# Twelve of 49 destination tiles of a graph convolution summed by edge: rows of h gathered by an indirect transfer and added by one-hot products

## The diff under test

The last 12 destination tiles no longer get counts. The projected h is also stored to HBM. For each of the 12 tiles, 36 chunks of 128 edges are fetched as rows of 2 KB by an indirect transfer that GpSimd issues, into a ring of four; VectorE makes a 128 x 128 one-hot of each chunk's destinations, and TensorE adds one-hot times rows into a bank of its own, begun with the tile's own h. The chunks (12 a step) stand between the count products of the other 37 tiles. The tail's buffers are single instead of double, and the loops are unrolled. In the input stage the second tile of each pair is normalised on ScalarE. The edge stage, which finds where the 12 tiles' edges begin, is left out of the diff below.

```diff
+CHUNKS = 36
+NG = 12
+GSTEPS = 3
+NN = NT - NG
+GROWS = 4
+GONES = 6
+KW = -(-NN // WIN)
...
+def store_h(sp, b, m, s):
+    n = tiles_of(b)
+    sp.wait_ge(s.split, 2 * b + n)
+    sp.dma_start(row_tiles(m.hrows, b), m.h[:, 2 * b:2 * b + n, :, :].rearrange("p t a d -> p t (a d)").bitcast(F32)).then_inc(m.h_kept, 16)
...
+                pool.iota(tile_i[:], pattern=[[P, NG]], base=NN * P, channel_multiplier=0).then_inc(s_tile, 1)
                 for b in range(NB):
                     pool.wait_ge(s_rstd, b + 1)
-                    for t in range(tiles_of(b)):
-                        last = pool.tensor_scalar(xs[b % RING][:, t, :], xs[b % RING][:, t, :], mv[b % 3][:, t, 0:1], rstd[b % 3][:, t:t + 1],
-                                                  ALU.subtract, ALU.mult)
-                    last.then_inc(s_xn, 1)
+                    pool.tensor_scalar(xs[b % RING][:, 0, :], xs[b % RING][:, 0, :], mv[b % 3][:, 0, 0:1], rstd[b % 3][:, 0:1],
+                                       ALU.subtract, ALU.mult).then_inc(s_xn, 1)
+                    if b < NG:
+                        pool.indirect_dma_start(out=codes[:, b, :], out_offset=None, in_=edges,
+                                                in_offset=bass.IndirectOffsetOnAxis(ap=m.gather_at[:, b:b + 1], axis=0)).then_inc(s_codes, 16)
...
+                        dve.wait_ge(s_tile, 1)
+                        dve.wait_ge(s_codes, 16 * NG)
+                        edge.later(dve.tensor_scalar(m.edge_src[:], codes[:], (1 << CODE) - 1, None, ALU.bitwise_and))
+                        edge.later(dve.tensor_copy(tile_f[:], tile_i[:]))
+                        edge(dve.tensor_scalar(dst_i[:], codes[:], CODE, None, ALU.arith_shift_right))
+                        edge.later(dve.tensor_tensor(m.edge_dst[:], dst_i[:], tile_f[:].unsqueeze(2).to_broadcast([P, NG, CHUNKS]), ALU.subtract))
...
+                    if 1 <= b <= NB and tiles_of(b - 1) == 2:
+                        a = b - 1
+                        act.wait_ge(s_shift, a + 1)
+                        act.activation(xs[a % RING][:, 1, :], xs[a % RING][:, 1, :], ACT.Identity, bias=shift[a % 3][:],
+                                       scale=rstd[a % 3][:, 1:2]).then_inc(s_xna, 1)
...
+def stream_low(act, t, m, s):
+    if t >= NN:
+        act.wait_ge(s.chunk, CHUNKS * (t - NN + 1))
+    else:
+        act.wait_ge(s.sum, t + 1)
+    wait(act, s.z, s.place[t])
+    act.activation(s.low_t[:], bank_of(t, s)[:, D:2 * D], ACT.Copy, scale=m.dis[:, t:t + 1]).then_inc(s.low, 1)
+def stream_add(dve, t, m, s):
+    dve.wait_ge(s.low, s.place[t] + 1)
+    wait(dve, s.tr, s.place[t])
+    dve.scalar_tensor_tensor(out=s.z_t[:], in0=bank_of(t, s)[:, 0:D], scalar=m.dis[:, t:t + 1], in1=s.low_t[:],
+                             op0=ALU.mult, op1=ALU.add).then_inc(s.z, 1)
...
+def edge_tail(t):
+    return NN + t // GSTEPS - 1 if t % GSTEPS == 0 and 0 < t <= NG * GSTEPS else None
...
+def gather_load(pool, n, m, g, s):
+    k, c = divmod(n, CHUNKS)
+    wait(pool, s.chunk, n - GROWS + 1)
+    pool.indirect_dma_start(out=g.rows[n % GROWS][:], out_offset=None, in_=m.hrows,
+                            in_offset=bass.IndirectOffsetOnAxis(ap=m.edge_src[:, k, c:c + 1], axis=0)).then_inc(g.rows_in[n % GROWS], 16)
+def gather_onehot(dve, n, m, g, s):
+    k, c = divmod(n, CHUNKS)
+    wait(dve, s.chunk, n - GONES + 1)
+    dve.tensor_scalar(g.one[n % GONES][:], m.iota16[:], m.edge_dst[:, k, c:c + 1], None, ALU.is_equal).then_inc(g.hot, 1)
+def gather_sum(pe, n, m, g, s):
+    k, c = divmod(n, CHUNKS)
+    if c == 0:
+        pe.wait_ge(g.ident_set, 1)
+        wait(pe, s.z, s.place[NN + k - 1] + 1 if k else 0)
+        pe.matmul(s.edge_ps[:], g.ident[:], m.h[:, NN + k, :, :].rearrange("p a d -> p (a d)"), start=True, stop=False)
+    pe.wait_ge(g.hot, n + 1)
+    pe.wait_ge(g.rows_in[n % GROWS], 16 * (n // GROWS + 1))
+    pe.matmul(s.edge_ps[:], g.one[n % GONES][:], g.rows[n % GROWS][:].bitcast(F32R), start=False, stop=(c == CHUNKS - 1)).then_inc(s.chunk, 1)
+def chunks_at(t, place, places):
+    if t >= NG * GSTEPS:
+        return ()
+    p = places[min(t % GSTEPS, 1)]
+    first = t * (CHUNKS // GSTEPS) + sum(p[:place])
+    return range(first, first + p[place])
...
+    PLACES = ((0, 0, 2, 2, 2, 2, 2, 2), (1, 2, 1, 2, 1, 2, 1, 2))
...
                                 for h in range(first, end):
-                                    last = pe.matmul(s.sum_ps[1 - r][:], counts[1 - r][:, h, :], m.h[:, h, :, :].rearrange("p a d -> p (a d)"),
+                                    last = pe.matmul(sum_ps[b % 2][:], counts[b % 2][:, h, :], m.h[:, h, :, :].rearrange("p a d -> p (a d)"),
                                                      start=(h == 0), stop=(h == NT - 1))
                                 if end == NT:
                                     last.then_inc(s.sum, 1)
+                            for n in chunks_at(t, q, PLACES):
+                                gather_sum(pe, n, m, g, s)
+                            if q == 2 and k is not None:
+                                stream_transpose(pe, k, m, s)
+                            if q == 6 and a >= 0:
+                                stream_transpose(pe, a, m, s)
...
                 pool.dma_start(m.acc[NPAD:MOE, :].rearrange("(t p) d -> p t d", p=P),
                                zero[:].unsqueeze(1).to_broadcast([P, (MOE - NPAD) // P, D])).then_inc(s_zeroed, 16)
+                with when(pool, m, GOOD):
+                    pool.wait_ge(m.h_kept, 16 * NB)
+                    for n in range(NG * CHUNKS):
+                        gather_load(pool, n, m, g, s)
                 pool.wait_ge(s_zeroed, 16)
...
                 for t in range(2, NT):
                     load(t)
+                    if t >= 8 and t % 2 == 0:
+                        store_h(sp, (t - 8) // 2, m, s)
+                for b in range((NT - 1 - 8) // 2 + 1, NB):
+                    store_h(sp, b, m, s)
...
+                sp.wait_ge(m.h_kept, 16 * NB)
...
+            @block.gpsimd
+            def _(pool):
+                with when(pool, m, GOOD):
+                    pool.wait_ge(m.h_kept, 16 * NB)
+                    for n in range(NG * CHUNKS):
+                        gather_load(pool, n, m, g, s)
             @block.vector
             def _(dve):
                 with when(dve, m, GOOD):
+                    dve.tensor_copy(g.ident[:], m.ident[:]).then_inc(g.ident_set, 1)
+                    widen(dve, 0, 0, HALF, s_v)
+                    widen(dve, 0, HALF, SPLIT, s_v)
+                    for t in range(NN + 1):
+                        k = edge_tail(t)
+                        for q in range(8):
+                            if q == 0 and k is not None:
+                                stream_add(dve, k, m, s)
+                            if q == 3 and k is not None:
+                                stream_stats(dve, k, m, s)
+                            if q == 4 and t >= 1:
+                                stream_add(dve, t - 1, m, s)
+                            for n in chunks_at(t, q, PLACES):
+                                gather_onehot(dve, n, m, g, s)
+                            if q in (2, 4) and t + 1 < NN:
+                                first = (q - 2) // 2 * HALF
+                                widen(dve, t + 1, first, first + HALF, s_v)
+                            if q == 7 and t >= 1:
+                                stream_stats(dve, t - 1, m, s)
...
             @block.tensor
             def _(pe):
                 with when(pe, m, GOOD):
+                    for t in range(NN + 1):
+                        k = edge_tail(t)
+                        for q in range(8):
+                            first, end = q * 6, (q + 1) * 6 if q < 7 else NT
+                            if t < NN:
+                                if q == 0:
+                                    pe.wait_ge(s_v, 2 * (t + 1))
+                                    wait(pe, s.z, s.place[t - 2] + 1 if t >= 2 else 0)
+                                if q == SPLIT // 6:
+                                    pe.wait_ge(s_a, t + 1)
+                                for h in range(first, end):
+                                    last = pe.matmul(sum_ps[t % 2][:], counts[t % 2][:, h, :], m.h[:, h, :, :].rearrange("p a d -> p (a d)"),
+                                                     start=(h == 0), stop=(h == NT - 1))
+                                if end == NT:
+                                    last.then_inc(s.sum, 1)
+                            for n in chunks_at(t, q, PLACES):
+                                gather_sum(pe, n, m, g, s)
+                            if q == 1 and k is not None:
+                                stream_transpose(pe, k, m, s)
+                            if q == 5 and t >= 1:
+                                stream_transpose(pe, t - 1, m, s)
...
```

(139 more changed lines are left out.)

216 lines of the change are left out of this document (126 added, 90 removed).

## The program it belongs to

```python
def _gcn_norm(row, col, n):
    deg = segment_sum(ones, col, num_segments=n)
    dis = where(deg > 0, rsqrt(deg), 0.0)
    return dis[row] * dis[col]
def _gcn_conv(z, W, b, row, col, n):
    norm = _gcn_norm(row, col, n)
    h = z @ W
    msg = h[row] * norm[:, None]
    return segment_sum(msg, col, num_segments=n) + b
z = _gcn_conv(_layernorm(x), W0, b0, row, col, n)   # row, col with loops added once more
z = _batchnorm(relu(z), g0, bt0)
z = _gcn_conv(z, W1, b1, row, col, n)
x = x + _batchnorm(relu(z), g1, bt1)
...
```

## Baseline

| | before |
|---|---|
| median of 3 runs | 2338.2 us (2336.71 to 2339.41) |
| profiled execution | 2336.8 us, span 2334.8 us |
| mean granted TensorE clock | 0.945 of full speed |
| busy: PE, weight load, DVE, ACT, POOL | 2008.8, 1553.6, 1205.3, 1076.2, 479.4 us |
| 400 to 1000 us (build, then project): PE, DVE, ACT, POOL busy | 574.4, 410.9, 426.6, 0 us |
| 1000 to 1160 us (product): PE, DVE, ACT, POOL busy | 160.0, 41.4, 44.6, 0 us |
| zeroing transfer at the head of the build, on GpSimd's queue | 6784 KB, 22.6 us to landing |
| counts loaded in the product, one tile | 784 KB, 4.4 us to landing |

### Its profile

One profiled execution on the slowest core, in us unless ns is written; L12 is line 12 of the kernel. 1 busy time (PEld: TensorE's weight loads), 2 busy tenths in 40 slices (PEclk: granted clock), 3 DMA queues, 4 the chain that ended last, 5 costly groups with the idle time before them and its releaser, 6 DMA issues. The chain is left out here.

```text
span 2334.8 us, 38181 instructions
## 1 busy us (share of the span) xinstructions
PE 2008.8 (86%) x11502; PEld 1553.6 (67%) x11502; DVE 1205.3 (52%) x2929; ACT 1076.2 (46%) x1754; POOL 479.4 (21%) x411
## 2 busy tenths in 40 slices
PE   1689999999999998799999999965527999999950
PEld 1467777777777776678888888854425666666630
DVE  6676777676777774622222222224473444444448
ACT  0357777777777775722223222214412333333324
POOL 5650000000000000000000000003323666666634
PEclk9989999999999999899999999987858999999985
DMA  3332111111111111422222222218583444444458
GB/s 97 82 126 85 64 62 64 55 59 62 64 64 50 64 62 67 128 94 88 85 80 80 80 80 83 86 50 293 166 204 106 65 64 66 66 66 64 65 112 254
DMA packets 135580, 213.39 MB, mean 91 GB/s; under 512 B 19551, under 2 KB 112093, under 8 KB 135349
## 3 DMA queue, kind: packets, MB, share of 16 engines
q1 hardware_dynamic: 105980, 160.25, 21.1%
q0 software_dynamic: 25056, 40.61, 9.9%
q10 hardware_dynamic: 4440, 11.31, 1.4%
HBM read 124.33 MB, written 94.22 MB: 94 GB/s over the span
## 5 line engine op out<-in xcount | busy, mean ns | idle before, releaser
L683 PE MATMUL sum_ps_b<-h,counts 128*128 128x512 f32 x2401 | 654.1, 408 | 0.0
L1166 PE MATMUL sum_ps_p<-h,wide 128*128 128x512 f32 x2401 | 559.2, 393 | 8.6 <-DVE wide L1100 8.6
L1166 PEld LDWEIGHTS sum_ps_p<-h,wide 128*128 128x128 f32 x2401 | 448.8, 189 | 100.9 <-DVE wide L1100 9.0
L683 PEld LDWEIGHTS sum_ps_b<-h,counts 128*128 128x128 f32 x2401 | 423.8, 189 | 71.9
L706 ACT ACTIVATE counts<-group_ps 128x784 fp32r<-128x784 f32 x392 | 323.9, 826 | 202.2 <-PE group_ps L674 202.1
L1248 POOL MEMSET gate_w_sb<- 128x256 f32 x1 | 0.3, 307 | 1405.2 <-POOLq L332 1405.2
L636 DVE TENSOR_TENSOR lo_onehot<-iota,loT 128x1024 bf16<-128x1024 f16 x392 | 267.5, 682 | 0.0
L674 PEld LDWEIGHTS group_ps<-key_onehot,lo_onehot 128*128 128x128 bf16 x3136 | 177.0, 116 | 101.0 <-issue 83.4
L674 PE MATMUL group_ps<-key_onehot,lo_onehot 128*128 128x98 bf16 x3136 | 227.6, 215 | 5.8 <-DVE lo_onehot L636 5.8
L1729 PEld LDWEIGHTS ye_ps<-ew,hidT 128*128 128x128 f32 x912 | 168.6, 190 | 78.5 <-issue 60.8
L630 DVE TENSOR_TENSOR key_onehot<-key_table,keyT 128x784 bf16<-128x784 f16 x392 | 218.0, 556 | 3.3 <-PE group_ps L674 2.3
(11 more groups left out here) (244 smaller groups left out, 2063.1 us busy)
## 6 DMA issues: line engine op xcount, KB each, us to landing
counts<-count_bytes SPq DMA_DIRECT2D x49, 784.0 KB, 3.3
bytes_in<-counts SPq DMA_DIRECT2D x49, 784.0 KB, 4.4
y_parts<-moe_sums SPq DMA_DIRECT2D x48, 256.0 KB, 3.5
ew<-in_L_ffn_w ACTq DMA_DIRECT2D x2, 4096.0 KB, 30.2
ew<-in_L_ffn_w SPq DMA_DIRECT2D x4, 2048.0 KB, 17.6
moe_sums<-zero_row POOLq DMA_DIRECT2D x1, 6784.0 KB, 22.6
z_t<-zt_b SPq DMA_DIRECT2D x49, 128.0 KB, 1.7
zt_in<-z_t SPq DMA_DIRECT2D x49, 128.0 KB, 2.2
```

The costliest lines, as they stand in the source:

```text
L683: last = pe.matmul(s.sum_ps[1 - r][:], counts[1 - r][:, h, :], m.h[:, h, :, :].rearrange("p a d -> p (a d)"), start=(h == 0), stop=(h == N ...
L1166: last = pe.matmul(s.sum_ps[r][:], counts[r][:, h, :], m.h[:, h, :, :].rearrange("p a d -> p (a d)"), start=(h == 0), stop=(h == NT - 1))
```

## Expected

TensorE was taken to bound the build and GpSimd's gather issues the product. Build -50, product +22, normalisation -10 and storing h +8 sum to -30 us: predicted 2308 us, range 2230 to 2430.

## On the chip

Slower: a run takes 9.6% more time than it did.

The kernel after takes 2563.0 us (2561.46 to 2565.46) against 2338.8 us, the median of four runs of the kernel before: ratio 1.0961, interval 1.0942 to 1.098. It is slower by 224 us. The span of its profiled execution is 2562.1 us.

The account below looks back on a forecast made before the run.

Parts of the forecast that it names:

- the pace of a gather: Product: one gather issued on GpSimd follows another every 1.25 us, so twelve take 15.0 us a step.
- the wait behind the zeroing transfer: Build: it starts late as gathers queue behind the 22.6 us zeroing transfer, some 15 us.
- gain of 50 us forecast: Build: 186 us saved by removing twelve tiles, against 120 us of added products and a late start; net about -50 us.
- The price of TensorE's work: Build: 444 added products at 0.27 us cost 120 us; twelve removed tiles at 15.5 us save 186 us.
- loss of 22 us forecast: Product: 590 us against 568 before, a net of +22 us.
- GpSimd would be the limit rather than TensorE: Product: twelve gather issues take GpSimd 15.0 us a step, where TensorE would need 14.2 us.
- the 590 us that were forecast: Product: 540 us of gather issues, about 25 us for start and last step, some 25 us for rows beside count loads.
- 25 us for the count loads on top: Product: some 25 us for moving 113 MB of rows beside the count loads.
- -2 us forecast together: Input and project: -10 us from the normalisation and +8 us for storing h.
- gain 10 us: Input: half of 59.4 us of normalisation leaves GpSimd, estimated at -10 us among many short waits.
- the 8 us forecast: Storing h, two times 12.8 MB, with the wait for it: perhaps +8 us.
- The rival: Both stages: gathers slowed beside VectorE's work to 1.7 us each, 734 us a stage, near 2520 us; slower overall 0.31.

## Afterwards

### Why the prediction was wrong

The prediction said 2308 us, a gain of 30 us; the kernel took 2563 us, 224 us more than before. Main cause: the rows gathered for the twelve tiles go through a ring of four slots, and a slot's round trip is too long for it. With all but eight of the 864 gathers left out, the kernel took 2266 us, 297 us less: the gathers cost more than the whole loss. With eight slots in the product alone it took 2430 us, 133 us less. With eight slots in both stages it took 2353 us, 210 us less; to make room there, VectorE's one-hots for the counts also ran two groups ahead instead of four, so the build's part of the 210 us is not shown by the ring alone. The 88 us from there to 2266 us are what the gathers cost even with eight slots.

**The step that failed** is the pace of a gather. The prediction took 1.25 us, the distance of GpSimd's issues in the edge stage, where nothing waits for a slot, and gave a slot's round trip no term. Measured, a gather follows another after 1.72 us in the build, the wait behind the zeroing transfer left out, and 1.68 us in the product. Of the 1.68 us, 1.08 are GpSimd's own time, stretched from 0.95; 0.30 are the pause that the 1.25 us held too; and 0.30 are waiting for TensorE to free a slot. TensorE takes its chunks at fixed places between its products, with none for 4.4 to 4.6 us between two of the twelve tiles, and waits in turn for late rows (81 us in the build, 121 us in the product). Four slots at 1.68 us give a round trip of 6.7 us, of which the landing alone is 3.9 us in the median.

**Build: gain of 50 us forecast, loss of 31 us measured.** The price of TensorE's work was about right: 767 us before less 50 us is 717 us, and the build takes 714 us with eight slots and 707 us without the gathers. Wrong was that the gathers cost nothing there beyond a late start. Twelve issues at 1.25 us are 15 us, less than the 18.8 us that the forecast's own terms give a step (15.5 + 12 x 0.27); with four slots the step took 20.1 us. The wait behind the zeroing transfer was also under-sized: TensorE stands 21.8 us for the first rows behind it, not 15.

**Product: loss of 22 us forecast, 178 us measured.** That GpSimd would be the limit rather than TensorE is right only once the ring is deep: with eight slots the product takes 618 us, 51 us over before, at 1.39 us a gather. With VectorE's casts on ScalarE too it takes 587 us, close to the 590 us that were forecast, though by another sum: 1.31 us a gather, not 1.25 with 25 us for the count loads on top. So 127 us is the ring, 32 us the casts that hold a gather back, and the remaining 19 us stand against the 22 us forecast. TensorE's mean granted clock over the product was lower too: 0.93 with four slots, 0.97 with eight, 1.00 without the gathers and before; what that alone costs was not measured.

**Input and project: -2 us forecast together, +17 us measured.** The input stage was to gain 10 us by moving half of the normalisation off GpSimd; with the edge stage it lost 10 us, though GpSimd's normalisation fell from 59.4 to 30.6 us. VectorE's waits for rows of x rose from 9.4 to 19.6 us, and the transfers' busy share over 82 to 170 us from 0.35 to 0.69 with h stored beside them. The change also gave GpSimd twelve gathers of edge codes there, 12.1 us, which the forecast left out. No run leaves out the stores or these gathers, so the cause stays open. The project stage lost 7 us; the 8 us forecast were for the stores of both stages.

**The rival** said that gathers slowed by VectorE's one-hots and casts would come every 1.7 us in both stages and end near 2520 us. The figure came out almost as measured, for another reason: the casts do slow the gathers, but moving them alone gave 47 us, while doubling the ring of the product alone gave 133 us.

### What to carry to other kernels

Price a stream of gathers by its round trip over the slots of its ring, not by the interval of its issues: issue, landing under the loads of that very stage, and the longest stretch in which the consumer takes nothing. Here that was 6.7 us over four slots where the issues alone had 1.25 us. When both sides of a ring wait for each other, and neither is busy throughout, try a longer ring first: here it gave up to 210 us. Look also at what runs beside the gathers: VectorE's wide casts stretched one from 0.95 us to as much as 2.13, and TensorE stood 21.8 us for the first rows behind a large transfer that GpSimd had just issued.

### Not expected of the hardware

After TensorE had stood 2.65 us for rows, in the stretch shown above, its granted clock fell: 1.00 in the stretch of the wait, 0.57 (near the lower level, 1.2 of 2.4 GHz) in the 4 us behind it, then 1.00 again; six products took 2.77 us there, where six at full clock took 1.52 to 1.64 shortly before. The same stretches show the transfers at 0.98 busy and 378 GB/s while a count load and gathers run together. Columns: stretch, length, busy us of PE, PEld, DVE, ACT, POOL, granted clock, DMA share, GB/s.

```profile
1427.00:1430.00 3.00, 0.34 (x3) 0.10 (x1) 1.35 (x2) 2.59 (x2) 1.74 (x2) 1.00 0.98 378
1430.00:1434.00 4.00, 4.00 (x11) 3.20 (x12) 1.07 (x4) 0.00 (x0) 1.11 (x2) 0.57 0.42 129
1434.00:1444.00 10.00, 8.78 (x38) 6.54 (x37) 2.42 (x6) 0.00 (x0) 7.80 (x8) 1.00 0.55 154
```
